# Two full-array products into an unused bank ahead of attention units' waits

## What was changed

A new item "keep" stands ahead of each unit in steps 7 to 11, 14 and 15, 19 to 22 and 26 to 53. It issues two matmuls of a 128 x 128 bf16 identity with the identity four times side by side (512 columns) into a bank that nothing uses at that time; nobody reads the result. Its own wait is for the last reader of the bank's earlier content. Only TensorE acts on the item, and it comes once for each channel's unit in a step. Counted from the lists, that is 10 + 4 + 8 + 50 = 72 items, or 144 products.

```diff
+        KEEP = {t: (5, s_yfo, NN) for t in range(7, 12)}
+        KEEP |= {t: (4, s_x, 8 * NN) for t in (14, 15)}
+        KEEP |= {t: (4, s_sgx, NP) for t in range(19, 23)}
+        KEEP |= {t: (4, s_py, 2 * NP - 1) for t in range(26, TB[0] + 1)}
 
         def tick(t):
             items = []
             for ch in range(2):
                 q, r = divmod(t - 6 * ch, NT2)
                 if 0 <= q < NP:
+                    if t in KEEP:
+                        items.append(("keep", t))
                     items.append(("max" if r < 6 else "exp", ch, q, r))
...
+            def keep(t):
+
+                b, done, count = KEEP[t]
+                e.wait_ge(done, count)
+                for _ in range(2):
+                    e.matmul(bank[b][:, :], identb[:, :], identb[:, :].unsqueeze(1).to_broadcast([128, 4, 128]), start=True, stop=True)
+
...
                 if kind in ("max", "exp"):
                     unit(*a)
+                elif kind == "keep":
+                    keep(*a)
```

## What the kernel has to compute

```python
x = x + _L0_attn_ref(_layernorm(x), ...)          # gated delta recurrence, 16 heads
x = x + _L0_ffn_ref(_layernorm(x), weight)        # x @ sign(weight).T
x = x + _L1_attn_ref(_layernorm(x), wq, wk, wv, wo)
x = x + _L1_ffn_ref(_layernorm(x), Wr, Wg, Wu, Wd)

def _L1_attn_ref(x, wq, wk, wv, wo):
    ...
    att = jnp.einsum('bsgmd,btgd->bgmst', q, k) / scale
    att = jnp.where(causal, -jnp.inf, att)
    att = jax.nn.softmax(att, axis=-1)
    ctx = jnp.einsum('bgmst,btgd->bsgmd', att, v).reshape(b, s, DIM)
    return ctx @ wo.T
```

## The kernel as it stood

| | before |
|---|---|
| median of 3 runs | 1275.28 us |
| lowest, highest | 1275.13, 1280.48 us |
| the profiled execution's own time | 1280.04 us |
| its span | 1278.2 us |
| PE busy | 1101.6 us (86%), 13760 products |
| DVE busy | 916.1 us (72%) |
| ACT busy | 803.1 us (63%) |
| POOL busy | 593.6 us (46%) |
| mean granted TensorE clock | 0.925 |

### Profiler output for the unedited kernel

How to read it: one execution, slowest core, us unless ns; L and a number is a source line. 1 busy time by engine, 2 the same in 40 slices (tenths; PEclk the granted TensorE clock), 3 DMA queues, 4 the chain that set the end, 5 groups by cost and what they waited for, 6 DMA issues and landing times. The chain is left out here.

```text
span 1278.2 us, 35409 instructions
## 1 busy us (share of the span) xinstructions
PE 1101.6 (86%) x13760; PEld 784.5 (61%) x13760; DVE 916.1 (72%) x1850; ACT 803.1 (63%) x1483; POOL 593.6 (46%) x1216
## 2 busy tenths in 40 slices
PE   5768899999999999999999989896877777798991
PEld 1113576776776676676677677674543333698991
DVE  5866889998899998899976877884457677352332
ACT  4756888888988888988865767752334433332330
POOL 2334466666576667567646565554010104004304
PEclk9878999999999999999988999996788877898996
DMA  7012222221222221221212222311011103388982
GB/s 246 1 43 68 56 69 54 55 72 53 55 71 53 54 73 54 52 74 53 54 49 79 55 67 56 73 33 27 8 18 17 26 9 113 131 289 281 322 303 56
DMA packets 131655, 106.23 MB, mean 83 GB/s; under 512 B 60112, under 2 KB 119376, under 8 KB 131232
## 3 DMA queue, kind: packets, MB, share of 16 engines
q1 hardware_dynamic: 129440, 99.76, 27.6%
q0 software_dynamic: 2048, 4.20, 1.0%
HBM read 84.06 MB, written 15.73 MB: 78 GB/s over the span
## 5 line engine op out<-in xcount | busy, mean ns | idle before, releaser
L1969 POOL TENSOR_TENSOR SU<-SU 128x14 f32<-128x14 f32 (+6 forms) x448 | 159.1, 355 | 35.1
L1965 POOL TENSOR_TENSOR SU<-SU 128x14 f32<-128x14 f32 (+6 forms) x448 | 146.3, 327 | 34.9
L1505 DVE SCALAR_TENSOR_TENSOR vc<-vy,conv,vc 128x512 f32<-128x512 f32 x192 | 151.7, 790 | 13.8 <-ACT vc L1192 13.4
L1505 DVE SCALAR_TENSOR_TENSOR kc<-ky,conv,kc 128x512 f32<-128x512 f32 x162 | 127.2, 810 | 10.7 <-ACT kc L1166 9.7
L2051 POOL TENSOR_TENSOR RR<-RR,nh 128x8 f32<-128x8 f32 x32 | 65.1, 2036 | 140.6 <-DVE RR L1647 140.5
L1851 DVE TENSOR_TENSOR vy<-bank,vc 128x512 f32<-128x512 f32 x46 | 31.8, 692 | 99.9 <-PE bank L1050 94.3
L733 PE MATMUL pair<-SM,KQ 64*128 64x128 f32 (+1 forms) x512 | 74.9, 370 | 17.8 <-DVE AM L1575 14.0
L1941 POOL TENSOR_TENSOR st<-st,nh 128x4 f32<-128x4 f32 x16 | 18.9, 1184 | 124.9 <-DVE st L1481 115.9
L697 PE MATMUL pair<-xnT,WQ 128*128 128x512 f32 x128 | 74.4, 663 | 0.2 <-DVE SM L1524 0.2
L665 PE MATMUL pair<-xnT,WQ 128*128 128x512 f32 x128 | 72.3, 650 | 1.5 <-ACT xnT L1154 0.8
L1808 DVE TENSOR_REDUCE SM<-pair 128x4 f32<-128x1024 f32 x32 | 39.1, 1223 | 45.0 <-PE pair L965 44.9
(11 more groups left out here) (314 smaller groups left out, 3176.8 us busy)
## 6 DMA issues: line engine op xcount, KB each, us to landing
AM<-in_wex_dram SPq DMA_DIRECT2D x32, 768.0 KB, 5.3
SM<-dscr SPq DMA_DIRECT2D x58, 256.0 KB, 3.8
V<-in_wex_dram SPq DMA_DIRECT2D x14, 768.0 KB, 5.7
et<-dscr SPq DMA_DIRECT2D x38, 256.0 KB, 3.7
SM<-fscr SPq DMA_DIRECT2D x64, 128.0 KB, 3.0
scratch<-AM SPq DMA_DIRECT2D x128, 48.0 KB, 1.8
SU<-scratch SPq DMA_DIRECT2D x256, 15.5 KB
xs<-idle SPq DMA_DIRECT2D x2, 1472.0 KB, 9.1
```

Of the source, the lines that this page charges most:

```text
L1505: e.scalar_tensor_tensor(c, y[:, :, k:k + 256], conv[:, ct, k:k + 1], c, ALU.mult, ALU.add).then_inc(s_c, 1)
L1965: e.tensor_tensor(tmp[:, 0:k, 0:15 - k], sub[:, 0:k, k:k + 1].to_broadcast([128, k, 15 - k]), sub[:, k:k + 1, k + 1:16].to_broadcast([128, ...
L1969: e.tensor_tensor(sub[:, 0:k, k + 1:16], sub[:, 0:k, k + 1:16], tmp[:, 0:k, 0:15 - k], ALU.subtract).then_inc(s_su, 1)
```

## Timing with the edit

New time over old: 1.0051, so slower.

The kernel with the change takes 1285.4 us (median of 34 runs, 1274.16 to 1290.66), the kernel before in the same rounds 1276.91 us. The ratio is 1.0051, with a 95% interval of 1.0034 to 1.0067: slower by about 6.5 us. The profiled execution of the kernel after has a span of 1283.0 us and a mean granted clock of 0.941, where the kernel before had 1278.2 us and 0.925. So TensorE ran at a higher clock and the kernel took longer.

A forecast was written before the change was run, and what follows sets the result against it. The prediction took TensorE's ordered list to bound the second block's attention, except in gaps behind VectorE's softmax. Products add 18 to 20 us, higher clock returns 24, net gain 4 to 8: 1269 us, range 1253 to 1287.

The forecast's parts named there:

- TensorE's list bounds this stage: Second block's attention, about 863 to 1118 us: TensorE's ordered list sets the time, except in 4 to 5 us gaps behind VectorE's softmax.
- a pair adds 0.45 to 0.5 us at full clock: Each of 72 pairs in the second block's attention adds that time, so TensorE gets 32 to 36 us more work.
- 40 to 50% of the pairs' time falls into waits: In the second block's attention, TensorE's idle time hides that share of the added products, leaving 18 to 20 us on the path.
- half-speed time falls from 95 to 30 or 35 us: In the second block's attention, thin busy stretches recover their clock sooner, so 60 us run at double speed.
- The 95 us: Predicted time at 1.2 GHz before the change, from a mean clock of 0.78 over some 220 us of the second block's attention.
- 60 us less at half speed give back 24 us: In the second block's attention, 60 us gained at double speed, three quarters of them TensorE's, return 24 us.
- The sum: For the second block's attention, 18 to 20 us added to the path against 24 us given back: net gain 4 to 8.
- The way to the other side: Attention gaps still pull the clock down as often, pairs run at half clock: 20 us or more added, about 1290; slower 0.26.
- One rival: From a follow-up, not the prediction: the added items' waits hold TensorE's list, so 3 us or more of loss stays; no chance given.

## Afterwards

### Why the prediction was wrong

The prediction was 1269 us, a gain of 4 to 8, with faster as the likeliest outcome and a range of 1253 to 1287 us. The kernel took 1285.4 us, just inside that range and on the other side: slower by 6.5 us (ratio 1.0051, 1.0034 to 1.0067). The main cause: the 144 products cost about 23 us in TensorE's ordered list, since only about a quarter of their time fell where TensorE waited, and the clock that they raised gave only about 17 us back. Both figures are estimates. They use the half-speed time of each run, which is the time at the lower granted clock, 1.2 GHz, and the slope of time against it over the runs of each kernel (0.31 to 0.44 us for each microsecond, 0.38 taken). Two runs show the two halves. With the same products on 32 x 32 of the array the cost stayed and the clock fell, and the kernel took 1314.12 us, 1.0332 of the kernel before. With 73 products only ahead of the eight units that had waited 1.1 to 5.1 us, half-speed time fell too, the list paid little, and the kernel took 1272.02 us, 0.9973 of the kernel before (0.9953 to 0.9992). With one product in place of each pair it took 1279.56 us, 1.0033 of it (1.0006 to 1.006), and the price by the same estimate was half, 12 us.

Point by point ("the stretch" is the attention's steps 6 to 53, which hold all added products, 190 us before and 202 after in the profiled executions; a pair is the two products ahead of a unit):

- That TensorE's list bounds this stage except in a few waits for VectorE's softmax work was right. VectorE's, ScalarE's and GpSimd's busy time in the stretch stayed the same to about 1 us, and two steps with four pairs and no wait grew from 5.81 to 7.72 us at full clock.
- That a pair adds 0.45 to 0.5 us at full clock was right: 0.48 us in those two steps, and 0.216 us from product to product in a row of 13.
- That 40 to 50% of the pairs' time falls into waits, which left 18 to 20 us on the path, was a mis-sized term (by its own figures it leaves 16 to 22). 144 products at 0.216 us are 31 us, and about 23 of them were paid: a quarter was hidden. TensorE's idle time was there, 47.8 us in the stretch, but 18.8 of it in five waits of up to 5.1 us, while a pair stands ahead of each of 72 units, most of which hardly wait; idle time fell by 10.4 us. The prediction had read that TensorE is idle for a quarter of the stage, and raised this to 40 to 50% with no row for it; the quarter would have been right. It counts where the added work stands: 73 products of the same kind, all ahead of the long waits, cost about 6 us.
- That half-speed time falls from 95 to 30 or 35 us, by 60, was the larger miss. It fell by 44 us over all runs (193.5 to 149.9 in the whole kernel), and in the profiled stretch by 29, from 74 to 45 us; how much of the 44 lies in the stretch the runs don't show. The 95 us counted in what lies ahead of the first pair, 29 us at half speed in the 43 us before the stretch (clock 0.66). And the long waits were only shortened (five for VectorE of 18.8 us in all before, six of 14.8 after): the clock still fell to 0.61 after the one at 1004 to 1008 us.
- The 95 us itself was a mean clock of 0.78 over 220 us, but the slices named cover 255 us, and the trace has 106 us at half speed there, of which only 74 lie in the stretch.
- That 60 us less at half speed give back 24 us, 0.40 us for each, was right in size: the slopes within the kernels are 0.31 to 0.44. By the prediction's own terms, half of 60 and three quarters of that, it is 22.5. With 44 us in place of 60 the slope of 0.38 gives 17 us back in place of 24.
- The sum was 18 to 20 less 24; it is 23 less 17. The give-back was too large by 7 us and the cost too small by about 4. With the fall of half-speed time missed alone the sum is a loss of about 2 us, with the cost missed alone a gain of about 1; the fall of half-speed time is the step that turns it.
- The way to the other side that the prediction named, that the clock would fall as often as before and the pairs run at half clock, isn't what happened. Its cost of 20 us or more was right, its "little given back" wasn't. The clock rose, from 0.925 to 0.941 in the profiled executions, and the kernel was slower all the same.

One rival fell to a run: with the 72 waits for the bank and no products the kernel took 1276.03 us, a ratio of 0.9999 (0.9963 to 1.0036). What stays open is how the gain is lost when the products stand in waits: half-speed time fell there by 25 us, worth 9 us by the slope, and 3.4 came out; one later wait, for VectorE behind GpSimd, grew from 2.0 to 5.7 us, and the rest wasn't traced.

### What to carry to other kernels

Work added to keep TensorE's clock up has a price in its ordered list wherever the engine isn't waiting. Put it ahead of the waits that the trace shows, fewer products in each than would fill it, and not evenly along the list. Even so, the gain here was 0.3%. Before forecasting a gain, count only the half-speed time that lies behind the first added product, and take the value of a microsecond at half speed from the spread of the kernel's own runs. For work spread evenly, take the share that waits can hide from the engine's idle share, here a quarter, and not more. A higher mean clock is no gain by itself; compare the time from one milestone of the work to the next.

### What the runs showed of the hardware

- A busy TensorE didn't hold the clock. With the added products on 32 x 32 of the array TensorE was idle for only 29 of 227 us of steps 6 to 53 and the granted clock was 0.76; with the same number of columns on the full array it was idle for 37 of 202 us and the clock was 0.89. Without added products it was idle for 48 of 190 us, at 0.81. So what the products use of the array bears on the clock. The Trainium skill, TensorE: Matmul & The Clock Gate, Part 1, says that the monitor sets the gate "based on how busy the PE has been recently". By busy time in the profile that doesn't order these two kernels; here the measurement decides.
- A product's time didn't depend on how much of the array it used: its median length was 385 ns on 32 x 32 and 379 ns on the full array, of 144 products each. At half clock a pair took 1.03 us in both.
- The same kernel differs from run to run by its half-speed time. Over 36 runs of the changed kernel span and half-speed time go together with a correlation of 0.94, from 1274.16 us to 1293.00 us; in the two profiles of before and after the work ahead of the first added product differed by 7.6 us, and by its half-speed time, 84 and 72 us, though the kernels are the same there.
